# Attention: weighted values of three key blocks at every third block's scores, projection matmuls between the other scores

### What does this kernel compute?

```python
q = x @ Wq + bq;  k = x @ Wk + bk;  v = x @ Wv + bv          # x is layer-normed
q, k, v = (to_heads(q), to_heads(k), to_heads(v))            # (B, 32 wide, 64 in all)
scores = jnp.einsum('bdsh,bdth->bdst', q, k) / SCALE
weights = jax.nn.softmax(scores, axis=-1)
feats = jnp.einsum('bdst,bdth->bdsh', weights, v)
...
x = x + feats @ Wo + bo
x = x + ffn(layernorm(x))          # gate, up: 2048 -> 5632; down: 5632 -> 2048
```

### What was edited?

Of each head's 16 blocks, numbers 0, 3, 6, 9 and 12 become visits: after their scores TensorE does the weighted values of all blocks up to the one before (three blocks; at a visit to number 0 the four blocks 12 to 15 of the head before). The other 11 blocks are gaps: after their scores comes a share of the production, evenly dealt out (288 matmuls over 22 gaps). The rounds of norms move to visits, the spreading of maxima to a gap, the order of the last values in a window changes by one exchange, and at the end of the last window four blocks instead of two are left after the last scores. The matmuls, exponentials, buffers and banks stay what they were.

```diff
+VISIT = (0, 3, 6, 9, 12)
+GAPS = [x for x in range(32) if x % 16 not in VISIT]
...
-           [(p, "v", i, ()) for i in (0, 4, 1, 5, 2, 3, 6, 7)]
+           [(p, "v", i, ()) for i in (0, 4, 1, 5, 2, 6, 3, 7)]
...
-STREAM += [(1, "v", i, ()) for i in (0, 4, 1, 5, 2, 3, 6, 7)]
+STREAM += [(1, "v", i, ()) for i in (0, 4, 1, 5, 2, 6, 3, 7)]
...
-ROUND_AT = {4: (1, "A"), 10: (1, "B"), 20: (1, "Q")}
-T_AT = {23: 1}
+ROUND_AT = {6: (1, "A"), 12: (1, "B"), 19: (1, "Q")}
+T_AT = {21: 1}
 for _p in range(2, NP):
-    ROUND_AT.update({32 * (_p - 1) + _x: (_p, _r) for _x, _r in ((14, "Q"), (24, "A"), (26, "B"))})
-    T_AT[32 * (_p - 1) + 29] = _p
+    ROUND_AT.update({32 * (_p - 1) + _x: (_p, _r) for _x, _r in ((16, "Q"), (25, "A"), (28, "B"))})
+    T_AT[32 * (_p - 1) + 30] = _p
...
-def paced(b):
-    w, x = b // 32, b % 32
+def target(b):
+
+    w, k = b // 32, len([x for x in GAPS if x <= b % 32])
     if w == 0:
-        return (FIRST * (x + 1) + 31) // 32
+        return (FIRST * k + 21) // 22
     if w == NP - 1:
-        return FIRST + (w - 1) * PER + min(LATE, 6 * (x + 1))
-    return FIRST + (w - 1) * PER + (PER * (x + 1) + 31) // 32
-
-
-def target(b):
-
-
-    return paced(b) if b % 2 == 1 else paced(b - 1) if b >= 1 else 0
+        return FIRST + (w - 1) * PER + min(LATE, 8 * k)
+    return FIRST + (w - 1) * PER + (PER * k + 21) // 22
...
 def aside(b):
-    return 6 * max(0, (b - 32 * (NP - 1) - 11) // 2)
+    return (60 * len([x for x in GAPS if 17 <= x <= b - 32 * (NP - 1)]) + 10) // 11
...
         load_wo(0)
         turn_values(w, late[0])
+        turn_values(w, late[1])
         spill(w - 1, 1)
-        turn_values(w, late[1])
+        turn_values(w, late[2])
...
         load_features(0, 8)
-        turn_values(w, late[2])
+        turn_values(w, late[3])
         load_features(8, w)
-        turn_values(w, late[3])
...
-            if w == NP - 1 and x in (18, 22):
-                add_ahead((x - 18) // 4)
-            if w == NP - 1 and x in (27, 29):
-                add_bias((x - 27) // 2)
+            if w == NP - 1 and x in (21, 26):
+                add_ahead((x - 21) // 5)
+            if w == NP - 1 and x in (28, 30):
+                add_bias((x - 28) // 2)
...
         for b in range(NB):
             scores(b)
-            if b % 2 == 0:
+            if b % 16 in VISIT:
                 while through < b:
                     weighted(through)
                     through += 1
...
-        weighted(NB - 2)
-        weighted(NB - 1)
+        while through < NB:
+            weighted(through)
+            through += 1
```

### Where does the old version spend its time?

How to read it: one execution, slowest core, us unless ns; L and a number is a source line. 1 busy time by engine, 2 the same in 40 slices (tenths; PEclk the granted TensorE clock), 3 DMA queues, 4 the chain that set the end, 5 groups by cost and what they waited for, 6 DMA issues and landing times.

```text
span 2964.4 us, 48232 instructions; the slowest of 8 cores (2959.0 to 2964.4 us)
## 1 busy us (share of the span) xinstructions
PE 2791.2 (94%) x18301; PEld 1168.7 (39%) x18402; DVE 1067.9 (36%) x1322; ACT 1447.7 (49%) x1354; POOL 275.2 (9%) x381
## 2 busy tenths in 40 slices
PE   5989999999999999999999999899999999999999
PEld 3533333333333333333333333344444444444443
DVE  6722433332342333333324333264232322223234
ACT  5976655556555556556556556733313132231301
POOL 3320111111101101101111111000000000000000
PEclk9999999999999999999999999999999999999999
DMA  9812122112222221111121110923727264462724
GB/s 278 224 22 36 26 36 38 34 33 38 35 35 31 42 36 30 25 34 21 22 38 19 24 34 15 258 75 120 236 68 230 86 197 144 142 199 86 233 64 172
DMA packets 147675, 260.63 MB, mean 88 GB/s; under 512 B 73902, under 2 KB 81660, under 8 KB 134908
## 3 DMA queue, kind: packets, MB, share of 16 engines
q1 hardware_dynamic: 137788, 221.80, 26.2%
q0 software_dynamic: 9664, 35.73, 7.3%
HBM read 261.95 MB, written 20.71 MB: 95 GB/s over the span
## 4 chain that ended last, share of the span: by engine, by line
PE 74%; ACT 11%; issue 10%; DMA 2%; DVE 1%; ACTq 0%; POOL 0%; SPq 0%; DVEq 0%; POOLq 0%
PE PSA L1000 33%; ACT pt L895 11%; PE PSA L1221 10%; PE PSA L1179 10%; PE PSA L1172 10%; PE PSA L1051 6%; PE PSA L1122 3%; DMA xst<-xb 2%; DMA vv<-vts 1%; ACT lnst L868 0%; PE PSA L1096 0%; PE PSA L1020 0%; DVE stat L648 0%; ACTq L894 0%; DMA wgi<-wg 0%
## 5 line engine op out<-in xcount | busy, mean ns | idle before, releaser
L895 ACT ACTIVATE pt<-PSA,biasB 128x1024 bf16<-128x1024 f32 x1024 | 1063.4, 1114 | 694.2 <-PE PSA L1051 691.1
L1000 PE MATMUL PSA<-lnxT,wb 128*128 128x512 bf16 x4352 | 989.4, 380 | 2.9 <-DVE lnxT L664 1.4
L1000 PEld LDWEIGHTS PSA<-lnxT,wb 128*128 128x128 bf16 x4352 | 405.9, 98 | 514.2 <-issue 67.1
L1051 PE MATMUL PSA<-qq,kk 64*128 64x512 bf16 x2048 | 357.2, 383 | 112.4 <-ACT pt L895 110.7
L1076 PE MATMUL PSA<-pt,vv 128*32 128x512 bf16 x4096 | 313.8, 383 | 6.2 <-DMA vv<-vts 6.2
L1172 PE MATMUL PSA<-ln2xT,wgb 128*128 128x512 bf16 x1378 | 309.2, 379 | 4.7 <-ACT wgb L904 1.8
L1179 PE MATMUL PSA<-ln2xT,wub 128*128 128x512 bf16 x1382 | 309.5, 379 | 1.4
L954 ACT ACTIVATE gsil<-PSA,sgc 128x1024 bf16<-128x1024 f32 x44 | 49.0, 1114 | 488.1 <-PE PSA L1172 488.1
L611 DVE TENSOR_SCALAR kk<-PSA,bks 64x512 bf16<-64x512 f32 x226 | 169.4, 750 | 295.0 <-PE PSA L1000 291.3
L1051 PEld LDWEIGHTS PSA<-qq,kk 64*128 64x128 bf16 x2048 | 87.5, 93 | 398.2 <-issue 398.1
L618 DVE TENSOR_SCALAR vts<-PSA,bvs 128x512 bf16<-128x512 f32 x120 | 90.1, 751 | 416.9 <-PE PSA L1000 416.7
(11 more groups left out here) (107 smaller groups left out, 1521.2 us busy)
## 6 DMA issues: line engine op xcount, KB each, us to landing
wdi<-wd SPq DMA_DIRECT2D x44, 1024.0 KB, 6.2
xst<-xb SPq DMA_DIRECT2D x32, 1024.0 KB, 11.8
wb<-wq POOLq DMA_DIRECT2D x16, 512.0 KB, 6.4
wob<-wo POOLq DMA_DIRECT2D x16, 512.0 KB, 7.1
owbf<-wob SPq DMA_DIRECT2D x4, 2048.0 KB, 16.7
out<-res SPq DMA_DIRECT2D x8, 1024.0 KB, 4.0
wb<-wk POOLq DMA_DIRECT2D x15, 512.0 KB, 7.4
wb<-wv POOLq DMA_DIRECT2D x15, 512.0 KB, 6.1
```

The source lines that it names most:

```text
L895: e.activation(out=pt[b % 4][:, qh * TO:(qh + 1) * TO], in_=bkf(2 * qh, 2), func=AF.Exp, bias=biasB[w % 2][:, x // 16:x // 16 + 1], scale= ...
L1000: m = e.matmul(ps.rearrange("p (i t) -> p i t", t=128), wt[:, fi * 128:(fi + 1) * 128], lnx4[:, i, :, fi, :], start=(fi == 0), stop=(fi == ...
L1051: t = e.matmul(bkf(2 * qh + th), kk[w % 2][r:r + 64, c:c + 128], qq[w % 2][h][r:r + 64, qh * 512:(qh + 1) * 512], start=True, stop=True)
```

### What were the times without the change?

| what | value |
|---|---|
| time, median of 3 runs | 2966.49 us (2966.28 to 2966.74) |
| profiled execution: time, span of the slowest core | 2965.93 us, 2964.4 us |
| spans of the 8 cores | 2959.0 to 2964.4 us |
| busy share of the span: PE, ACT, DVE, POOL | 94%, 49%, 36%, 9% |
| granted TensorE clock, mean of the slowest core | 0.997 |
| scores (L1051), first and last start | 163.6 us, 1934.4 us |
| TensorE idle before scores until an exponential (L1051 on L895) | 110.7 us, 247 times |
| exponentials L895: count, mean | 1024, 1114 ns |

### What did the forecast say?

TensorE was taken to bound the attention windows; 4.2 us less per 16 blocks gave 117 us over 14 full windows, with perhaps 5 from the last: 2966.5 - 122 = 2845 us. Predicted 2846 us, range 2830 to 2878.

### Did it help?

The kernel now needs 4.3% less time.

The changed kernel takes 0.9571 of the time before (95% interval 0.9552 to 0.959): 2836.45 and 2841.02 us against a median of 2966.61 us, 4.3% faster. (The median over all four runs, 3092.71 us, holds two runs in which one die ran at a lower clock throughout; the ratio leaves them out.) The profiled execution took 2841.02 us, the slowest of its cores 2838.3 us, against 2964.4 us.

The account below looks back on a forecast made before the run.

Parts of the forecast that it names:

- The wait, 0.65 us a round, goes: TensorE's wait before each round's second scores, 0.65 us of 7.13, should go once a third block's weighted values precede them.
- The changes of operand stay at 32 in 16 blocks: TensorE's operand swaps in 16 blocks stay 32, at 0.13 us each with production and 0.11 with weighted values.
- ScalarE is busy 2.23 us of a block's 3.57: In the attention windows ScalarE has slack, busy 2.23 us of each block's 3.57.
- The terms of the sum: TensorE's time for 16 blocks: scores, production, weighted values, norm rounds and a four-block allowance, together 52.9 us against 57.1.
- The norm rounds, no longer hidden in a wait, cost 0.5 us in 16 blocks: Norm rounds, so far hidden in the wait, now cost an estimated 0.5 us in the 16-block sum.
- 14 full windows give 117 us: Saving 4.2 us in 16 blocks over 28 heads in the 14 full windows gives 117 us.
- The four-block visit costs 0.5 us: At the four-block visit the exponential waits for a `pt` buffer; 0.5 us was allowed.
- The last window gains 5 us: The last attention window gains perhaps 5 us.
- The way to the other side: Long visits starve ScalarE, moving the wait behind each of 160 visits; 0.9 us more at each gives about 2989 us.
- The first window: The first attention window is near ScalarE's pace and gains nothing.
- Three blocks at a visit: Rival: the gain comes from three blocks' weighted values in one stretch, five stretches a head instead of eight; no chance given.
- The even dealing of the production over 22 gaps: Rival: the gain comes from dealing the production evenly over 22 gaps; no chance given.

### Why was the prediction right, and where its terms were off?

The main cause of the measured outcome (4.3% faster) is that TensorE no longer waits for ScalarE before the second scores of every round. Before, these scores followed the first ones after 1.95 us, and their second half could start only 2.81 us after, when the second exponential had ended: 0.65 us lost in a round of 7.13. With a third block's weighted values ahead of them they come after 2.59 us and run in one piece; in the 14 full windows TensorE's idle time for the exponential fell from 95.5 us to 0.4, and these windows became 130.8 us shorter. Two runs show the cause. With the exponentials cut to half their columns and TensorE's order as it was, the kernel fell to 2817 us (0.9498 of before), and a full window to 105.1 us; the change brought it to 105.3. With the third block put back behind the scores, and all else of the change kept, the wait returned and the kernel took 2934 us (0.9891). That the forecast of 2846 us came so close is in part luck: it had 13.8 us too little for the full windows and 9.7 too much for all the rest, and the two nearly cancel.

In what follows a round is two blocks of the old order. A visit is a block of the new one whose scores are followed by the weighted values of three blocks (four at the start of a head), and a gap is one whose scores are followed by production matmuls. A head has 16 blocks, a window two heads.

- *The wait, 0.65 us a round, goes.* Right: with short exponentials a round of the old order takes 6.48 us for 7.13. TensorE's idle time before scores for an exponential fell from 110.7 us to 15.9 over the whole kernel, and the idle time shown is less than the loss, since the modelled end of the torn-off half covers some of the wait. The loss is read from starts.
- *The changes of operand stay at 32 in 16 blocks and cost 0.11 and 0.13 us each.* Right: a gap with 13 production matmuls takes 3.45 us with its scores (1200.38 to 1203.83), as summed. The Trainium skill, page TensorEngine Tiling (Array Packing), section Key Properties, says that a change of tiling mode drains the engine. The trace agrees as far as it can, with about 0.1 us wherever the tile's shape changes; it does not show a drain as such.
- *ScalarE is busy 2.23 us of a block's 3.57.* Slightly too high: its row has 232.7 us for 112 blocks, 2.08 us each, since the records of neighbouring exponentials overlap. The terms of the sum add up to 52.8 us, not 52.9. Neither changes the forecast.
- *The norm rounds, no longer hidden in a wait, cost 0.5 us in 16 blocks.* Right: one takes 0.32 us (1248.40 to 1248.72) and a window has three, 0.48 us for 16 blocks.
- *14 full windows give 117 us.* They gave 130.8: the sum came to 105.8 us a window, the trace has 105.3, and the old window is 114.6 us rather than the 114.2 of the rounds read. Two small errors, 0.5 and 0.4 us, times 14.
- *The four-block visit costs 0.5 us.* It cost about 0.3: the exponential does wait there until the first of the four blocks has freed its `pt` buffer, and the next scores take 0.89 us for 0.61.
- *The last window gains 5 us.* Wrong in sign on the slowest core, and the step that failed: the window took 92.5 us for 89.4, 3.1 more (the medians of the eight cores are 88.9 and 88.5). The forecast gave no working for this term; for a gain the wait for the exponential must go here too, and two things stood in the way. First, the last values come by DMA: TensorE's wait for them ended 46.5 us after the window's start before (1894.91 - 1848.37) and 46.6 after (1766.11 - 1719.48). What TensorE saved ahead of it was lost again; it stood still for 5.11 us instead of 2.59 (and 3.66 at an earlier one). Second, the 3.1 us were lost behind that wait, where the rest of the window took 45.9 us for 42.9, with about as much work left (two blocks' scores less, five matmuls of the output projection more). A gap has only five or six matmuls of the output projection there, and the wait for the exponential stayed: three blocks take 7.20 us (1781.34 to 1788.54), 2.40 each, where two took 4.54 before (1927.07 to 1931.61), 2.27 each. A new wait of 1.82 us for the attention's results, which come back by DMA, lies there too; how the 3.1 us divide among these waits and the lower clock after each idle stretch stays open. With the short exponentials two blocks take 3.89 us in this part, and the window took 82.1 us although its wait for the values ended 45.6 us after its start. So the exponentials bind this part, and not the loads alone. That the loads set the end of the wait for the values is read from the traces; no run was made with them moved.
- *The way to the other side (long visits starve ScalarE, 0.9 us at each).* Did not come about in the full windows: the scores after a three-block visit wait for nothing. It does where production is scarce. Behind the values of the last window ScalarE stands idle 0.95 us in three blocks, before 0.36 in two. The first window, with only five matmuls in a gap, takes 80.7 us for 80.1, no gain, as forecast.

The rivals fall with the same runs. Three blocks at a visit are not needed: in pairs, with three production matmuls ahead of the second scores, a round took 6.58 us and the kernel 2881 us (0.9712). It stayed some 42 us behind the change, 39 of them in the full windows (108.1 us each for 105.3): by the traces, a second change of operand in every round costs 0.10 us (6.58 for 6.48), some 22 us in 224 rounds, and production right behind the norm rounds and maxima waited 18.5 us for VectorE, where the changed kernel waits 3.2. The even dealing of the production over 22 gaps is not enough either: it was kept in the run that took 2934 us.

### What carries over to other kernels?

Where a fixed order makes one engine hand over to another and take back within the same round, read the distance between the two handovers from their starts and compare it with the time of the work handed over; whatever independent work fits in between fills the wait, and it has to be just as long. What is moved there must not itself need something that has only just been started (here a bank that VectorE was still emptying). Sum the windows with another mix of work or another supplier separately: a window with too little independent work for its gaps, or one that waits for a DMA, gained nothing here (80.7 us for 80.1, 92.5 for 89.4).

### What did the runs show of the hardware?

Two exponentials of 128x1024 behind each other take less than twice one: every record has about 1.11 us (the mean is 1111 ns), and a pair has 2.12 from its start to its end, so that the second starts 1.01 us after the first. None of them runs alone in these kernels.

```profile
1206.97 2.12 ACT L894 ACTIVATE pt<-PSA,biasB 128x1024 bf16<-128x1024 f32 x2 [0.47 <-PE PSA L1050]
```

Halving the columns takes an exponential from 1.11 us to 0.68, not to 0.56.

The wait for the values in the last window costs more than its 5 us, because the clock falls. The stretches of the changed kernel, with the granted clock in the third column from the right (PE, PEld, DVE, ACT and POOL busy ahead of it, DMA share and GB/s behind):

```profile
1719.48:1760.40 40.92, 36.78 (x325) 13.96 (x324) 10.53 (x12) 33.81 (x33) 0.59 (x1) 0.95 0.57 128
1760.40:1766.10 5.70, 0.60 (x2) 0.11 (x3) 0.00 (x0) 0.00 (x0) 0.00 (x0) 0.50 1.10 195
1766.10:1770.50 4.40, 4.39 (x44) 1.87 (x48) 0.00 (x0) 2.12 (x2) 0.00 (x0) 0.53 1.13 210
```

The granted clock was 0.50 while TensorE stood still (1.2 GHz of its two levels, 1.2 and 2.4) and still 0.53 over the 4.4 us behind it. There the four blocks' weighted values held the engine for 4.74 us (1766.11 to 1770.85); at the start of the same window, at a granted clock of 1.00, four blocks took 2.71 (1720.01 to 1722.72). The kernel before shows the same: after it had stood still for 3.66 us, the granted clock was 0.55 over the next 2.6 us.
